# Experts' buffers held per stream, the residual put in over the gate, and new orders of steps

### Which function is being tuned?

```python
# block 0: sparse attention (top-96 keys picked by an indexer), then two layers of windowed attention and a GELU FFN
h = layernorm(x) * (1 + ca) + sa
x = x + ga * attention_0(h)
h = layernorm(x) * (1 + cb) + sb
x = x + gb * ffn_0(h)                       # two layers: qkv, 64-token windows, GELU-gated FFN
# block 1: (new sa, ca, ga, sb, cb, gb)
h = layernorm(x) * (1 + ca) + sa
x = x + ga * attention_1(h)                 # 16 heads of 8
h = layernorm(x) * (1 + cb) + sb
x = x + gb * experts(h)

def experts(h):                             # 16 experts, 8 per token, and a shared one
    scores = sigmoid(h @ gate_w.T)
    chosen = top_k(scores + expert_bias, 8)
    comb   = 2.826 * scores[chosen] / sum(scores[chosen])
    y = sum over e of comb[e] * (silu(h @ w_gate[e].T) * (h @ w_up[e].T)) @ w_down[e].T
    return y + (silu(h @ shared_gate.T) * (h @ shared_up.T)) @ shared_down.T
```

### Which lines change?

- `late.hT`, `late.y2` and `late.gate_row` exist once per stream instead of once; `late.x_res` is gone. Of the routing arrays only the combined weights (`late.comb`) remain per stream, the other five are now shared.
- VectorE writes x / gate into `m.fT` after the last attention (`x_shared`); TensorE turns that instead of `m.xT`; ScalarE puts it into `late.y2[s]`, on which GpSimd then adds the experts' outputs. At the end GpSimd only adds `y` and `y2` and multiplies by the gate; the addition of the residual behind it is gone, and one addition of the first group, which had been left out, is there.
- The next batch's copy into `m.xT` waits for `x_shared` instead of `route_mm`; `route_mm` is waited for before the first write of `m.fT`. Waits on the batch before, of the other stream, became waits on the batch before of the same stream.
- The table `mask_i` is staged and kept in bfloat16. `STEPS_IN_TURN`, `BUSY` and `LENT` are new for all engines. The counts in `BUSY` add up to 256 + 272 = 528 products before and 119 + 109 = 228 after.

```diff
-BUSY = [("e0h4fu00000002000000001000000000c000000001000002200000b000004004020300000100000000000000008000000002000000000000"
+BUSY = [("00e40y0009000000000000000000000050000000000000000000000300000300000000000000000000000000000000000003000000000000"
...
-        self.hT = part(0, L)
...
+        self.hT = [part(L * s, L) for s in range(NS)]
+        self.moe_g, self.moe_h = part(512, 1024), part(1536, 1024)
+        self.y, self.y2 = tokens(2560), [tokens(2816 + 256 * s) for s in range(NS)]
...
+        self.gate_row = [part(3840 + D * s, D) for s in range(NS)]
+        self.routing = part(4096, 160).rearrange("p (i k e) -> p i k e", i=5, k=NT)
+        self.comb = [part(4256 + 32 * s, 32).rearrange("p (k e) -> p k e", k=NT) for s in range(NS)]
...
                 claim([1], ("ln_out", 1))
+                if r > 0:
+                    pe.wait_ge(*at("ln_out", 0))
                 keep_busy(bank[1][:, 0:L])
...
                 bank = borrowed(0, "x_res", 1)
+                pe.wait_ge(*at("x_shared", 1))
                 pe.wait_ge(*at("ln_out", 6))
...
-                    pe.transpose(bank[:, P + P * k:P + P * k + P], m.xT[:, cols(k)], ident[:, :])
+                    pe.transpose(bank[:, P + P * k:P + P * k + P], m.fT[:, cols(k)], ident[:, :])
...
                 if r > 0:
-                    act.wait_ge(*at("route_mm", 0))
+                    act.wait_ge(*at("x_shared", 1, r - 1))
                 copy(m.xT, bank[0][:, 0:L]).then_inc(*one("xT_copied"))
...
-                if last is not None:
-                    act.wait_ge(*Signals(sig, last[0]).at("y_ready", 1, last[1]))
-                act.activation(late.x_res, bank[:, P:3 * P].rearrange("p (k n) -> p k n", k=NT), ACT.Copy)
-                act.activation(late.gate_row, bank[:, 3 * P:], ACT.Copy).then_inc(*one("x_res"))
+                if of.r > 0:
+                    act.wait_ge(*at("y_ready", 1, of.r - 1))
+                act.activation(late.y2[s], bank[:, P:3 * P].rearrange("p (k n) -> p k n", k=NT), ACT.Copy)
+                act.activation(late.gate_row[s], bank[:, 3 * P:], ACT.Copy).then_inc(*one("x_res"))
...
-                yield from modulated(1, m.fT, 4)
+                yield from modulated(1, m.fT, 4, *([at("route_mm", 1, r - 1)] if r else []))
...
-                last = before_in_experts(s, r)
-                yield from modulated(5, late.hT, 10, *([Signals(sig, last[0]).at("e_up", 9, last[1])] if last else []))
+                dve.wait_ge(*at("x_updated", 3))
+                dve.tensor_scalar(m.fT, m.xT, gate_inv[:, b:b + 1], None, ALU.mult).then_inc(*one("x_shared"))
+                yield
+                yield from modulated(5, late.hT[s], 10, *([at("e_up", 9, r - 1)] if r else []))
...
-                    if g > 1:
-                        last_ = st.mark(pool.tensor_tensor(late.y2, late.y2, late.tmp[:, 0, :, :], ALU.add))
-                        yield
-                        st.wait(last_)
-                    first = late.y2 if g > 1 else late.tmp[:, 0, :, :]
-                    pool.tensor_tensor(late.y2, first, late.tmp[:, 1, :, :], ALU.add).then_inc(*one("e_pool"))
+                    last_ = st.mark(pool.tensor_tensor(y2, y2, late.tmp[:, 0, :, :], ALU.add))
+                    yield
+                    st.wait(last_)
+                    pool.tensor_tensor(y2, y2, late.tmp[:, 1, :, :], ALU.add).then_inc(*one("e_pool"))
...
-                last_ = st.mark(pool.tensor_tensor(late.y, late.y, bc(late.gate_row, 1, NT), ALU.mult))
-                yield
-                st.wait(last_)
-                pool.tensor_tensor(late.y, late.y, late.x_res, ALU.add).then_inc(*one("y_ready"))
+                pool.tensor_tensor(late.y, late.y, bc(late.gate_row[s], 1, NT), ALU.mult).then_inc(*one("y_ready"))
```

More of the change, by code:

```diff
@@ L39 @@
 ROUTE = 2.826
-PACKED = {"ident": (P,), "mask_i": (LW + RANKS + WMAX,), "source": (2,), "cT": (2, B), "w_kv": (DC + DR,),
+PACKED = {"ident": (P,), "source": (2,), "cT": (2, B), "w_kv": (DC + DR,),
           "w_ki": (2 * DH,), "w_qi": (IH * DH,), "w_dq": (DQ,), "ln_gb": (2, 2), "b1": (2, 2, 3), "b2": (2,),
@@ L97 @@
 STEPS_IN_TURN = {
[L98 to L129, removed]
@@ L130 @@
-    "pool": ("0g1g01110h1h0i1i041405220a291b0114250211250f1h0i1i04140d2102291e0111250211250f1h0i1i0414210f291f0123112301210121"
-            "0922061h0i1i04142k"),
-    "sp": ("07130216011102220511011721031121041101110116210111022104110111011623"),
-}
-BUSY = [("e0h4fu00000002000000001000000000c000000001000002200000b000004004020300000100000000000000008000000002000000000000"
[L135 to L139, removed]
@@ L140 @@
-LENT = ("2302746017403740433723475337266453365645012330121032342475370170565763313302107474015377743132475607130167760102"
-        "01230123201112010201232013120301")
+    "pe": ("09120211031203120411031102110a13091102120311011a02110311071101180111051104120111021102110114031a0111011102110116"
+            "0511011509120311071104120611061203110212011201110612011402180211011b0215051501120216031703110211021109130a110511"
+            "011402110311021307180312011201130111021b011801110112011403190315041221120312021502120111021101130112021102130211"
+            "0111011101110211021121021221012211220211210223032211271121120222022203211121120311032211041103120711011202240321"
+            "031221110721142111211321110112051101120121022105110211021221032101211101210214021121162113021901140512051a031105"
+            "11041101110611081102130813051104140119031g0213011303120114011102150115011204110211091104110511011104110411021103"
+            "130712071204130112021b01120212031601110111011b011802110218011101110113021202150113021301110112021202120511022101"
+            "2111230411012111210121012111211124112512231101210211011202120412012111041102110212051104122202220121021102211101"
+            "1123130212021101110112021206142111011204120221022103230311012202210122130111011221152112021301150113021101120c14"
+            "01140611021101110a1303110611021204110413021h0111021h011301120113051301110113011402110212051108130c12041101130512"
+            "0212051107120113011402180115021702130113011201110218031601130212031302120217011101110111011202110212011201120111"
+            "0111031221110221012112230211250211210228110212211221032102120111032107241202110311021104122102210322012103122412"
+            "211301110212041203110116021301130221011204120311211222011222011203160121031121031602110411071404120215071202110a"
+            "110211011101110a11031303130113021d011601140117011103190111011801130311021101110c11081204140912021105110311031203"
+            "12011402180111021b0116021404160211011501140211011101120111021201110115011201110112021101110112021202120311231224"
+            "1123112412231121112211211121122o"),
@@ new lines @@
+    "act": ("0411091104110511021103110311031701110112011102180214051204110111011201110712031101110511051202110112011201120214"
+            "0311011101110114021101120111041301110111021104120411031101140412011601120313021802130111021103140113011206110211"
+            "051101120611011302120112031105140115031901130113011301120211011403140111011104140211011b0411210b1203130112051221"
+            "0213022301120311011104110121042101210221022211220113022102230216211221031703120317021121012104120211211203132304"
+            "1103110b21032205150216211302120113041201110314041101120112011503110111011104110111021101110215011301110112011401"
+            "1402120114011204160211031101110211031107120211031203130312011206110111021401160212041504160115021101140218011602"
+            "110112011101120a110a21011102231101110411051205220111022101132213211123120211012102130113011421011301180313021621"
+            "1105210121120111021201211122061509110321061123032102122103172111031406150212051303130112031304110112041102130111"
+            "0211011i01110113011101120114031407110113061107110112031302130613021401110113021602150213021204140112011303120214"
+            "021c02120a120513011203110221120111032111221204112201211107110212032302210122110113041422021202231d05130112021123"
+            "1104110313210322011202110215021101110813210221011321120211021102112112071101120313031204120211011301140311011208"
+            "1102130111021602150113021302180313011501110112021102130511051202120512021105150312011101130216031501130414021101"
+            "13021203130211021f031208110a1321112112241121132215211223152f"),
@@ new lines @@
+    "dve": ("1102110z0q110311021204130414011702140312031601160211011301180612021201170111041306150714011307110115011401140315"
+            "0111021401110411011202110212021107110912071401120216031804110117011501110314031302110412021202120111061307110614"
+            "03110211021701110311011902110112011a0111011601120113021101110212011203120413041305120312021f21120626012202250122"
+            "0d110121022103210421110a1121022111022207221121112101231103210122022201210322012312210611011301140114021201150115"
```

(107 more changed lines are left out.)

### Where does the old version spend its time?

How to read it: one execution, slowest core, us unless ns; L and a number is a source line. 1 busy time by engine, 2 the same in 40 slices (tenths; PEclk the granted TensorE clock), 3 DMA queues, 4 the chain that set the end, 5 groups by cost and what they waited for, 6 DMA issues and landing times.

```text
span 1374.3 us, 29830 instructions
## 1 busy us (share of the span) xinstructions
PE 1190.0 (87%) x11362; PEld 834.1 (61%) x11362; DVE 904.1 (66%) x2920; ACT 879.0 (64%) x2273; POOL 365.7 (27%) x580
## 2 busy tenths in 40 slices
PE   7879888968999878987999988987989988887897
PEld 6546555645766556655666755565666665555576
DVE  3866877564675867665677577766477686676534
ACT  3435777647575668854866587764667577784473
POOL 0530333101440422210531132321064042221012
PEclk9899999999999999999999999999999999999999
DMA  8121000000120100000102000000012100000000
GB/s 307 52 74 29 2 1 1 1 5 5 51 76 12 24 1 1 1 1 5 51 23 68 21 6 1 1 1 1 9 52 76 25 12 2 1 1 1 1 1 8
DMA packets 31790, 34.82 MB, mean 25 GB/s; under 512 B 19168, under 2 KB 23712, under 8 KB 31136
## 3 DMA queue, kind: packets, MB, share of 16 engines
q1 hardware_dynamic: 31648, 32.92, 7.9%
HBM read 25.46 MB, written 7.44 MB: 24 GB/s over the span
## 4 chain that ended last, share of the span: by engine, by line
PE 43%; DVE 22%; ACT 19%; DMA 4%; issue 4%; POOL 2%; SPq 2%; POOLq 0%; DVEq 0%; ACTq 0%
ACT arena L1523 5%; ACT arena L1264 4%; DVE small L2059 3%; PE ps L623 3%; DMA idxb<-idx_scratch 3%; PE ps L1226 3%; PE ps L1217 2%; PE ps L805 2%; PE ps L1122 2%; PE ps L1236 2%; PE ps L1141 2%; ACT L1253 2%; PE ps L763 2%; DVE arena L1865 2%; DVE arena L1707 2%
## 5 line engine op out<-in xcount | busy, mean ns | idle before, releaser
L1264 ACT ACTIVATE arena<-ps 128x512 f32<-128x512 f32 (+8 forms) x576 | 258.8, 471 | 191.9 <-PE ps L1141 24.0
L2241 POOL TENSOR_TENSOR arena<-arena 128x512 f32<-128x512 f32 x64 | 81.2, 1280 | 239.0 <-DVE arena L1732 237.7
L1523 ACT ACTIVATE arena<-arena,small 128x128 f32<-128x128 f32 (+1 forms) x256 | 130.0, 512 | 2.3 <-DVE small L1996 2.0
L1707 DVE CUSTOM_DVE_ANT_0 arena<-ps,mask_w_bf 128x128 f32<-128x128 f32 (+1 forms) x256 | 67.6, 320 | 57.0 <-PE ps L747 56.8
L2059 DVE TENSOR_REDUCE small<-ps 128x4 f32<-128x1024 f32 x64 | 75.5, 1219 | 27.2 <-PE ps L1122 26.8
L1576 ACT ACTIVATE arena<-ps 128x512 f32<-128x512 f32 x128 | 66.8, 604 | 33.6 <-PE ps L1161 33.5
L590 PE MATMUL ps<-mean_mat 128*128 128x256 bf16 x528 | 81.2, 287 | 6.3 <-ACT arena L1264 4.0
L686 PE MATMUL ps<-packed,arena 128*128 128x128 f32 x384 | 60.6, 281 | 23.2 <-DVE arena L1702 11.9
L1920 DVE TENSOR_TENSOR gath<-ps,rank_tab 96x512 f32<-96x512 f32 x96 | 62.8, 681 | 25.2 <-PE ps L623 12.6
L1470 ACT ACTIVATE arena<-arena,small 128x224 f32<-128x224 f32 (+1 forms) x128 | 56.7, 449 | 27.8 <-DVE small L1944 27.8
L1226 PEld LDWEIGHTS ps<-w_experts,late 128*128 128x128 f32 x544 | 66.9, 194 | 10.0 <-DVE late L2167 3.9
(11 more groups left out here) (296 smaller groups left out, 2972.5 us busy)
## 6 DMA issues: line engine op xcount, KB each, us to landing
idxb<-idx_scratch SPq DMA_DIRECT2D x24, 512.0 KB, 5.1
score_scratch<-arena SPq DMA_DIRECT2D x96, 64.0 KB, 1.7
w_experts<-in_experts SPq DMA_DIRECT2D x3, 1088.0 KB, 16.1
w_wqkv<-in_wqkv SPq DMA_DIRECT2D x1, 1536.0 KB, 8.1
arena<-score_scratch SPq DMA_DIRECT2D x96, 16.0 KB, 2.0
arena<-in_x SPq DMA_DIRECT2D x8, 128.0 KB, 2.2
out_x<-late SPq DMA_DIRECT2D x8, 128.0 KB, 1.8
packed<-in_packed SPq DMA_DIRECT2D x2, 503.0 KB, 4.0
```

What stands on the lines that cost most here:

```text
L1264: return act.activation(dst, src, ACT.Copy)
L1523: ins = act.activation(probs, probs, ACT.Exp, bias=nb[s][:, i, h:h + 1], scale=cqs[s][:, T, hh_:hh_ + 1], accum_out=ls[s][:, i, h:h + 1])
L1707: ins = dve.tensor_tensor_reduce(masked[:, h, 0:n], bank[h % 2][:, n * (h // 2):n * (h // 2) + n], mask, 1.0, least(h), ALU.add, ALU.max, ...
L2241: ins = pool.tensor_tensor(own, own, turned, ALU.add)
```

### How fast was the old version?

| what | value |
|---|---|
| time, median of 3 runs | 1375.78 us (1372.59 to 1379.72) |
| profiled execution: span | 1374.3 us |
| TensorE products (PE) busy | 1190.0 us, 87%, 11362 instructions |
| VectorE (DVE) busy | 904.1 us, 66% |
| ScalarE (ACT) busy | 879.0 us, 64% |
| GpSimd (POOL) busy | 365.7 us, 27% |
| chain that ended last | PE 43%, DVE 22%, ACT 19%, DMA 4%, issue 4%, POOL 2% |
| experts, first product to last store | 318 to 1372 us |

### What was predicted before the run?

No engine is full where the change acts; the order of steps, fixed per engine, decides the time. Terms 15 + 2 + 0.8 - 1, about 17 us, off 1375.8 gave 1359 us, 8 times in 10 between 1336 and 1386.

### Did it help?

New time over old: 0.957, so faster.

The changed kernel takes 1319.48 us (median of 4 runs, 1311.96 to 1325.30) against 1377.75 us for the kernel before on the same chip (1372.59 to 1382.90). The ratio is 0.957, with a 95% interval of 0.952 to 0.963: faster by 4.3%, about 58 us.

The account below looks back on a forecast made before the run.

Parts of the forecast that it names:

- The filler term: On TensorE, 300 fillers fewer are 46 us less work, mostly in gaps; a third, 15 us, counted as time won.
- The freed waits: ScalarE's 8.4 us wait before the copy of the residual goes with the new buffers; 2 us of it counted.
- The step at the end: At the end the residual is no longer added after the gate: one GpSimd step, 0.72 us plus 0.07 us issue, goes.
- the new work: One VectorE scaling of 128x256 per batch, one setup copy and a GpSimd add off the end; small, 1 us lost.
- The way to the other side: Fewer fillers lower the clock some 3%, costing 18 us; short runs add gaps: 1389 us. Slower by over 0.5%: 0.23.
- Table loads of ScalarE: Part of the slower case: an order in much shorter runs adds table loads on ScalarE; no size of their own.

### Why was the prediction wrong in size?

The main cause of the measured 4.3% is the new order of steps with its new bank loans. With the same buffers and the same 528 filler products it took the kernel from 1375.7 to 1340.8 us, 35 of the 58 us. The shorter filler table gave 21 us more, and only in the new order. The direction was forecast, but with 17 us, and the measured time lies outside the range that was given.

Between the kernel before and the changed one stand two kernels that were measured, each with one part of the change more:

| kernel | us | step | forecast |
|---|---|---|---|
| before | 1379.0 (1377.8 beside the changed kernel) | | |
| new buffers and waits, old order, 528 fillers | 1375.7 | 3 | 2 + 0.8 - 1, about 2 |
| new order and bank loans, 528 fillers | 1340.8 | 35 | no term |
| new filler table, 228 fillers (the changed kernel) | 1319.5 | 21 | 15 |

- **The step that failed** was to give the order of steps no term of its own. The prediction said that the order decides the time, and that gaps stay gaps unless the new order fills them. Yet in its sum the order appears only through the fillers: 46 us fewer, most of it in gaps, a third counted as time won, 15 us. The runs showed 35 us from the order and the loans at the full number of fillers. The filler term itself was near, 15 against 21 us.
- **The fillers.** That most of their time stands in gaps that stay gaps was true of the old order: with the new filler table alone the kernel took 1390.8 us instead of 1379.0, and of 30 us of filler time 22 came back as idle time. In the new order 11 of 28 us came back.
- **A reading that was off.** The prediction took 81.2 us of filler off TensorE's busy time and got 1109 us of real products and 265 us of gaps. Of the 81.2 us, 22.3 overlap with real products, so it is 1131.1 and 243.2 us, and the 300 fillers less freed 31 us of TensorE and not 46. After the change the 243.2 us are 200.5 us, 42.7 of the 64.1 us between the two profiled spans. The other 21.4 us are shorter time of the real products, about 16 of them by the ratio of the mean clocks in these two executions, 0.979 and 0.993.
- **The freed waits** were forecast at 2 us, from the 8.4 us in which ScalarE stood until the other batch's sum was done. With all new buffers and waits but the old order the ratio was 0.997 (0.993 to 1.000), so the term was about right there. That wait was gone, but ScalarE stood 6.3 us longer one step earlier. In the new order, putting the two waits between the streams back cost about 12 us (1331.4 against 1319.5 us). So some 12 of these 56 us hang on the freed waits, a part that the prediction did not have.
- **How sensitive the order is.** With 217 of TensorE's 2189 steps exchanged with a neighbour the changed kernel took 1448.6 us, 129 us more, with 71 us more idle time and a granted clock of 0.938 instead of 0.993 in the profiled executions. This shows that the place of steps can cost that much; it does not show what the new order did better than the old.
- **The step at the end** came as forecast: one GpSimd step of 0.72 us and 0.07 us of issue fewer behind the last product. The 1 us counted for the new work was not measured by itself.
- **The way to the other side** was that 300 fillers fewer lower the granted clock and end at 1389 us. That the old order with 228 fillers took 1390.8 us is close to this by luck: the 1389 us were meant for the new order and a clock lower by 3%, while the old order's runs had 0.954 to 0.963 against 0.964 to 0.981. In the new order the clock did not fall but rose, to 0.981 to 0.993 over the runs. Most of the gain is there without that: the changed kernel took 1320.1 and 1325.3 us in its two runs at 0.981, and a run of the kernel before at that same clock took 1374.2 us, 49 to 54 us more.
- **Table loads of ScalarE**, feared with shorter runs, came to 85 in the two main groups instead of 83, 2.6 us.

How much of the order's gain hangs on the next batch's input no longer waiting for the experts' first step was not measured; the new order cannot run without it. The engines' orders and the bank loans were not told apart either: none of them ran with the others of the other version. And the two filler tables differ in places as well as in number, so what each of these is worth stays open.

The Trainium skill, "Perfetto Trace Analysis", section "Optimization Strategy", says to look for gaps on the engine in question and for what its next instruction waits on. The waits listed for the kernel before bear on it: its longest group on TensorE, before the products whose maxima VectorE takes, is 21.3 us, then 10.3 us with the new order and 528 fillers, and 11.3 us in the changed kernel.

```profile
PE ps L1122 <- DVE arena L2065: 21.3, 16, 1.9
```

```profile
PE ps L1140 <- DVE arena L2087: 10.3, 13, 1.8
```

But the waits are many and short, and no single one told of the gain.

### What carries over to other kernels?

Where several streams share engines in fixed orders, count TensorE's time without a real product, idle and filler together, as the room that a new order has. Here it was 243 us, and the whole change took 43 of it. Give a new order a term of its own in the sum, beside the fillers and the waits. Remake the filler table with each order: here the same table gained 21 us in one order and cost 12 us in the other. Measure looser buffers with an order made for them as well, since here they gave about 3 us without it and about 12 with it. A wait that is gone may only move one step earlier or later, so add up the waits around it before you count it.

### What did the runs show of the hardware?

- With a tenth of TensorE's steps exchanged with a neighbour the kernel took 9.8% longer, about half of it as gaps and half as longer busy time: the same products took 1205.1 us at a mean clock of 0.938 and 1137.5 us at 0.993. The gaps in the four longest groups of waits were short, 0.6 to 1.7 us on average and 3.0 us at most.
- More fillers did not mean a higher clock. In the new order 228 fillers at their own places ran at 0.981 to 0.993, and 528 at the places of the other order at 0.972 to 0.981. Why was not looked into.
- The time of a group of products on the page can overlap with other products. The 528 fillers have 81.2 us on the page of the kernel before, but only in 58.9 us did no real product run beside them.
